# A vision tower of ViT blocks on one core: three token streams instead of one batch, and a convolution by depth chunks

**Profile.** How to read it: one execution, slowest core, us unless ns; L and a number is a source line. 1 busy time by engine, 2 the same in 40 slices (tenths; PEclk the granted TensorE clock), 3 DMA queues, 4 the chain that set the end, 5 groups by cost and what they waited for, 6 DMA issues and landing times.

```text
span 219.7 us, 2960 instructions
## 1 busy us (share of the span) xinstructions
PE 191.9 (87%) x982; PEld 138.5 (63%) x983; DVE 141.3 (64%) x382; ACT 91.8 (42%) x198; POOL 55.1 (25%) x113
## 2 busy tenths in 40 slices
PE   6599999999996989857899799999989998787764
PEld 6478884674784878733488578767645565663332
DVE  0123453547399769784798658836585479998892
ACT  2011238546542774422344125486744221134771
POOL 1146664512416612002000400411003141162100
PEclk9999999999999999999999999999999999999999
DMA  6999999993002993000000000000000000000001
GB/s 151 212 201 257 219 265 236 299 373 149 1 0 41 415 423 126 0 0 0 3 1 0 0 3 0 0 0 1 3 1 0 0 3 0 0 0 0 3 25 36
DMA packets 8634, 18.95 MB, mean 86 GB/s; under 512 B 787, under 2 KB 6291, under 8 KB 7851
## 3 DMA queue, kind: packets, MB, share of 16 engines
q1 hardware_dynamic: 8619, 18.77, 30.4%
HBM read 18.44 MB, written 0.33 MB: 85 GB/s over the span
## 4 chain that ended last, share of the span: by engine, by line
PE 42%; DVE 27%; DMA 8%; ACT 7%; SPq 6%; issue 4%; POOL 3%; DVEq 0%; POOLq 0%; ACTq 0%
PE bank L347 39%; DMA at0p_sb<-in_at0p 8%; PE bank L358 3%; DVE kvb L1388 2%; DVE sc L1226 2%; DVE prod L1224 2%; DVE kvb L1362 2%; DVE S L1364 2%; SPq L305 2%; DVE prod L1242 2%; DVE stats L1178 2%; POOL rstd L1099 2%; SPq L318 2%; SPq L315 1%; ACT hm L1047 1%
## 5 line engine op out<-in xcount | busy, mean ns | idle before, releaser
L347 PE MATMUL bank<-cw_sb,x_sb 120*128 120x256 f32 x180 | 41.0, 381 | 3.0 <-DMA x_sb<-in_xk 1.8
L347 PEld LDWEIGHTS bank<-cw_sb,x_sb 120*128 120x128 f32 x180 | 33.6, 190 | 10.0 <-DMA x_sb<-in_xk 2.6
L347 PE MATMUL bank<-tw,lnT 128*128 128x256 f32 (+1 forms) x108 | 34.3, 452 | 0.9 <-ACT kvb L797 0.6
L1098 POOL TENSOR_SCALAR veps<-mv 128x1 f32<-128x1 f32 (+1 forms) x35 | 10.2, 291 | 91.0 <-DVE mv L1179 90.7
L797 ACT ACTIVATE kvb<-bank 128x256 f32<-128x256 f32 (+3 forms) x43 | 19.2, 448 | 28.7 <-PE bank L347 21.8
L1178 DVE BATCH_NORM_STATS2 stats<-pe 128x6 f32<-128x256 f32 x18 | 7.7, 425 | 34.7 <-ACT pe L797 34.6
L797 ACT ACTIVATE pe<-bank 128x256 f32<-128x256 f32 (+1 forms) x27 | 10.0, 370 | 37.7 <-PE bank L347 34.1
L353 PE MATMUL bank<-ones 128*128 128x128 f32 x162 | 22.1, 293 | 2.4 <-POOL S L1090 1.3
L347 PEld LDWEIGHTS bank<-tw,lnT 128*128 128x128 f32 x108 | 19.0, 190 | 7.4 <-issue 5.3
L1099 POOL TENSOR_TENSOR rstd<-veps,nhalf 128x1 f32<-128x1 f32 (+1 forms) x35 | 22.8, 652 | 2.9
L353 PEld LDWEIGHTS bank<-ones 128*128 128x128 f32 x162 | 20.7, 205 | 4.1 <-POOL S L1090 1.3
(11 more groups left out here) (212 smaller groups left out, 289.0 us busy)
## 6 DMA issues: line engine op xcount, KB each, us to landing
x_sb<-in_xk SPq DMA_DIRECT2D x5, 900.0 KB, 18.0
gu_sb<-in_moe_gu SPq DMA_DIRECT2D x2, 1024.0 KB, 17.4
x_sb<-in_moe_d SPq DMA_DIRECT2D x1, 1280.0 KB, 5.8
tw<-in_tokw SPq DMA_DIRECT2D x2, 512.0 KB, 19.1
tw<-in_tokw SPq DMA_DIRECT2D x1, 1024.0 KB, 25.1
x_sb<-in_ffg SPq DMA_DIRECT2D x1, 1024.0 KB, 7.9
x_sb<-in_ffu SPq DMA_DIRECT2D x1, 1024.0 KB, 10.0
x_sb<-in_ffd SPq DMA_DIRECT2D x1, 1024.0 KB, 12.0
```

The source lines that it names most:

```text
L347: return te.matmul(o, l, r, start=(c == 0), stop=(c == n - 1))
L1098: link(po.tensor_scalar(veps[0:r, i:i + 1], mv[0:r, i, 1:2], EPS, None, ALU.add))
```

**Old kernel.**

- time, median of 3 runs: 222.5 us (221.77 to 223.05)
- the profiled execution: 221.53 us, span 219.7 us
- TensorE busy: 191.9 us, 87%
- VectorE busy: 141.3 us, 64%
- ScalarE busy: 91.8 us, 42%
- GpSimd busy: 55.1 us, 25%
- chain that ended last: TensorE 42%, VectorE 27%, DMA 8%, ScalarE 7%
- loaded from HBM: 18.44 MB

**Task.**

```python
# tokenizer: b = 64 images, 4 windows of 9 patches, C = 256, 8 heads
pe = conv(x, conv_w, stride=14)                      # contraction 588
red = grid.mean over the 9 patches of a window
q = ln(red) @ la_wq;  kv = ln(win) @ la_wkv          # win: all 9 patches
agg = softmax(q * C**-0.5 . k) . v                   # over the 9 patches
local_out = red + agg @ la_proj_w + la_proj_b
cls_out = class token from an attention over the 4 tokens of local_out
h = concat([local_out @ mod_w + mod_b, cls_out])     # (64, 5, 256)
# trunk
h = h + causal_attention(layernorm(h), ternary-like integer weights, 16 heads)
h = h + moe(layernorm(h))       # 8 experts, 2 chosen, width 128; shared of width 256
h = h + causal_attention_rope(layernorm(h))
# last block: activations rounded to 255 levels by row, weights to -1, 0, 1
h = h + bitlinear(silu(bitlinear(layernorm(h), w_gate)) * bitlinear(layernorm(h), w_up), w_down)
```

**Patch.** The patch layout in memory stays. The 4 tokens are regrouped: stream 0 holds tokens 0 and 1, stream 1 holds tokens 2 and 3, stream 2 the class token, and each stream goes through all trunk stages alone, the experts too. Each engine's steps stand in an explicit list in which the steps of the streams alternate; PSUM banks are taken and given back in the order of TensorE's list (`full` and `free`). Patches are loaded by depth chunks of 128 rows (the last has 80) that span all 18 tiles; the nine A tiles are held side by side in five banks and get one chunk after the other. Because a stream's rows lie in two halves of the patch layout, each tile's product is made of two with 64 outputs. The weights of the convolution are issued from ScalarE's queue. In the experts the tokens are now the stationary side and the weights of two experts move (512 columns); the hidden rows are turned ahead of the down product, and the router's coefficient is applied as a per-row scale in ScalarE's copy of the up half, which replaces the products that spread it. Key and value of all tiles are made by one product of 512 columns. The sum over the class token's values is made by products with the identity. Most trunk normalisations move from VectorE to ScalarE, with GpSimd giving the shift. In the last block the row is centred by its mean and rounded from that (the row's inverse deviation cancels in the grid and enters the scales only). The filler products fall from 81 to 53. The trace of the kernel before shows two records for each of them.

```diff
-BLK = [0, 2, 1, 3, 4]
...
+ROWS = (P, P, NB)
+TOKENS = ((0, 1), (2, 3), (4,))
+STREAM = (0, 0, 1, 1, 2)
+PAIRS = (8, 0, 2, 4, 6)
+NQ = len(PAIRS)
...
+TENSOR_ORDER = steps("""
+    cv.0 cv.1 cv.2 cv.3 cv.5 cv.4 cv.6 cv.7 cv.10 cv.8 cv.11 cv.15 cv.12 cv.16 cv.20 cv.17 cv.21 conv.10 cv.22
+    cv.13 cv.9 conv.9 T.0 cv.18 cv.14 cv.23 conv.12 T.1 cv.19 T.2 cv.24 conv.15 T.3 conv.11 sumA.0 kv.0 conv.13
+    T.4 kv.1 conv.14 kv.2 qT.0 T.5 kv.3 q.0 kv.4 T.6 kv.5 T.7 kv.6 T.8 kv.7 T.9 kv.8 T.10 kv.9 clsT.0 conv.16
+    T.11 T.12 conv.17 T.13 gq.0 kv.10 aggT.0 T.14 T.15 proj.0 kv.11 loT.0 kv.12 mod.0 qT.1 kv.13 lnloT.0 q.1
+    kv.14 xT0.0 kv.15 qkv0.0 T.16 qkv0.1 T.17 kv.16 kv.17 yT0.0 ao0.0 xTm.0 gu.0 rt.0 gu.1 aggT.1 proj.1 gu.2
+    loT.1 hT.0 mod.1 lnloT.1 gu.3 hT.1 gs.0 dn.0 xT0.1 qkv0.2 hT.2 qkv0.3 pT.0 gv.0 gu.4 sumB.0 dn.1 hT.3 fold.0
+    dn.2 cls.0 hT.4 dn.3 yT0.1 dn.4 ao0.1 xT0.2 xT1.0 qkv0.4 xTm.1 qkv1.0 gu.5 rt.1 qkv1.1 gu.6 yT0.2 gu.7 hT.5
+    ao0.2 gu.8 hT.6 gu.9 dn.5 xTm.2 hT.7 dn.6 rt.2 hT.8 dn.7 cgu.0 hT.9 dn.8 yT1.0 dn.9 cT.0 cgu.1 ao1.0 cgu.2
+    cT.1 xT1.1 cgu.3 qkv1.2 cT.2 cgu.4 qkv1.3 cdn.0 xTq.0 cdn.1 cT.3 cdn.2 cT.4 cdn.3 cdn.4 ff.0 cfo.0 xT1.2
+    qkv1.4 yT1.1 ao1.1 ff.1 yT1.2 xTq.1 ao1.2 ff.2 ff.3 fT.0 fT.1 xTq.2 ff.4 ff.5 fd.0 fT.2 fT.3 fd.1 fT.4 fT.5
+    fd.2
+""")
+SCALAR_ORDER = steps("""
+    cp.0 cp.1 cp.2 conv.10 conv.9 T.0 cp.3 T.1 conv.12 abs0.0 T.2 cp.4 conv.15 T.3 conv.11 T.4 conv.13 kv.0 kv.1
...
+WARM = {
+    ("cv", 1): 4, ("xTm", 0): 11, ("xT0", 2): 2, ("xT1", 0): 2, ("xT1", 2): 9, ("yT1", 1): 5, ("yT1", 2): 11,
+    ("fg", 1): 2, ("fT", 2): 7,
+}
...
+            load_x(0, (0, 2)).then_inc(ld_xfirst, 16)
+            load_x(0, (2, NPATCH)).then_inc(ld_x[0], 16)
+            for c in range(1, CK):
+                load_x(c, (0, NPATCH)).then_inc(ld_x[c], 16)
+            sp.dma_start(tw[:, :, W_KV:W_P], tokw[:, :, W_KV:W_P]).then_inc(ld_tkv, 16)
...
+            def claim(kind, i):
+
+                b = bank_of(kind, i)
+                if TURN[kind, i]:
+                    te.wait_ge(free[b], TURN[kind, i])
+                for _ in range(WARM.get((kind, i), 0)):
+                    te.matmul(bank[b][:, 0:P], ones[:, :], ones[:, :], start=True, stop=True)
+                return b
...
+            def conv_chunk(n):
+
+                c, k = n // 5, n % 5
+                b = claim("cv", n) if c == 0 else k
+                if n == 0:
+                    te.wait_ge(ld_xfirst, 16)
+                if n == 1 or (c and k == 0):
+                    te.wait_ge(ld_x[c], 16)
+                if k == 0:
+                    te.wait_ge(ld_cw[c], 16)
+                r = DEPTH[c][1] - DEPTH[c][0]
+                tiles = range(2 * k, min(2 * k + 2, NPATCH))
+                for t in tiles:
+                    cols = slice(t % 2 * C, (t % 2 + 1) * C)
+                    for v in range(2):
+                        last = te.matmul(bank[b][v * NB:(v + 1) * NB, cols], xs[0:r, c, v, t, 0, :], cw_sb[0:r, c, :],
+                                         start=(c == 0 and t % 2 == 0),
+                                         stop=(c == CK - 1 and t == tiles[-1]))
+                if c == CK - 1:
+                    last.then_inc(full[b], 1)
...
             def conv(i):
-                if i in X_LOADS:
-                    te.wait_ge(ld_x[X_LOADS.index(i)], 16)
-                if i >= 2:
-                    te.wait_ge(ev["conv"], i - 1)
-                cols = slice(i * P, (i + 1) * P)
-                for c in range(CK):
-                    if i == 0 and c in (0, 2):
-                        te.wait_ge(ld_cw[c // 2], 16)
-                    last = mm(bank[i % 2][:, 0:C], x_sb[0:CP, c, cols], cw_sb[:, c, :], c, CK)
-                last.then_inc(pe_step["conv"], 1)
+                b = claim("conv", i)
+                for c, (first, end) in enumerate(DEPTH):
+                    r = end - first
+                    for v in range(2):
+                        last = mm(bank[b][v * NB:(v + 1) * NB, 0:C], xs[0:r, c, v, i - NPATCH, 1, :], cw_sb[0:r, c, :], c, CK)
+                last.then_inc(full[b], 1)
...
+            def gate_up(n):
+                j, m = n // NQ, PAIRS[n % NQ]
+                b = claim("gu", n)
+                if n in (0, 1, 3):
+                    te.wait_ge(ld_gu[(0, 1, 3).index(n)], 16)
+                read("xTm", j)
+                o = bank[b][:, :].rearrange("p (e g d) -> p e g d", e=2, g=2)
+                for c in range(KC):
+                    last = mm(o, xT[:, c, j * P:(j + 1) * P], gu_sb[:, m:m + 2, :, c, :], c, KC)
+                last.then_inc(full[b], 1)
+
+            def hidden_T(n):
+                b = claim("hT", n)
+                te.wait_ge(hid_ready, n + 1)
+                for e in range(2):
+                    last = te.transpose(bank[b][:, e * P:(e + 1) * P], hid[:, n % 2, e, :], ident)
+                last.then_inc(full[b], 1)
...
+                read("hT", n)
+                for e in range(2):
+                    last = mm(bank[5][:, 0:C], hidT[:, n % 2, e, :], dn_sb[:, PAIRS[q] + e, :], 2 * q + e, NM)
+                if q == NQ - 1:
+                    last.then_inc(full[5], 1)
...
+                    te.wait_ge(cval_ready, layer + 1)
+                    for s in range(T):
+                        last = mm(bank[b][:, 0:P], cprod[:, s, :], ident, s, T)
...
+            def gate(n):
+
+                b = bank_of("gu", n)
+                ve.wait_ge(up_ready, n + 1)
+                if n >= 2:
+                    ve.wait_ge(full[4], TURN["hT", n - 2] + 1)
+                o = bank[b][:, :].rearrange("p (e g d) -> p e g d", e=2, g=2)
+                ve.scalar_tensor_tensor(hid[:, n % 2, :, :], th[:, n % 2, :, :], 1.0, o[:, :, 0, :], ALU.add, ALU.mult
+                                        ).then_inc(free[b], 1)
+
...
+            def centre(j):
+                r, i = ROWS[j], LN["ffn", j]
+                ve.wait_ge(var_ready, i + 1)
+                link(ve.tensor_scalar(xn[0:r, j, :], h[0:r, j, :], mv[0:r, i, 0:1], None, ALU.subtract))
...
+                link(ve.tensor_reduce(amax[0:r, col], xn[0:r, j, :], AX.X, ALU.max, apply_absolute_value=True))
+                link(ve.tensor_scalar(amax[0:r, col], amax[0:r, col], 1.0 / 127.0, 1e-5 / 127.0 * EPS ** 0.5, ALU.mult, ALU.max))
+                ve.reciprocal(sx[0:r, col], amax[0:r, col]).then_inc(fx_ready, 1)
...
+            def ff_grid(k):
+                j, half = k // 2, k % 2
+                r = ROWS[j]
+                ve.wait_ge(hq_ready, VECTOR_COUNT["fs", j])
+                o = hm[0:r, j % 2, half * 512:(half + 1) * 512]
+                ve.tensor_scalar(o, o, sh[0:r, j:j + 1], MAGIC, ALU.mult, ALU.add).then_inc(hv_ready, 1)
...
```

More of the change, by code:

```diff
@@ L33 @@
 CP = 120
+DEPTH = [(c * P, min((c + 1) * P, CONV_K + 4)) for c in range(CK)]
 NPATCH = 9
-X_LOADS = [0, 1, 3, 6, 9, 12, 15, 18]
 NT = 2 * NPATCH
@@ L55 @@
 G_LQ, G_LKV, G_GQ, G_GKV = 0, 2, 4, 6
[L58 to L89, removed]
@@ new lines, in bank_turns @@
+def bank_turns():
+    turns = [[] for _ in range(8)]
+    for kind, i in TENSOR_ORDER:
+        if kind == "ff":
+            named = [("fg", i), ("fu", i)]
+        elif kind == "cv":
+            named = [(kind, i)] if i < 5 else []
+        elif kind == "dn":
+            named = [("acc", i // NQ)] if i % NQ == 0 else []
+        elif kind == "cdn":
+            named = [("acc", 2)] if i == 0 else []
+        elif kind == "cfo":
+            named = [("acc", 3)]
+        else:
+            named = [(kind, i)]
+        for name in named:
+            b = bank_of(*name)
+            if b is not None:
+                turns[b].append(name)
+    return turns
@@ L96 @@
+TURN = {name: n for turns in bank_turns() for n, name in enumerate(turns)}
+STATS = {"stat": "tile", "qst": "q", "clst": "cls", "lo": "lo", "tr": "at0", "clr": "at0", "att0": "moe", "moe": "at1",
+         "att1": "ffn"}
+LN_ORDER = [(STATS[kind], 2 if kind == "clr" else i) for kind, i in VECTOR_ORDER if kind in STATS]
 LN = {k: i for i, k in enumerate(LN_ORDER)}
+ROOT = {k: i for i, k in enumerate(k for k in GPSIMD_ORDER if k in LN)}
 NLN = len(LN_ORDER)
-TRUNK_NORMS = ("at0", "moe", "at1", "ffn")
@@ L100, with counts @@
[L100 to L112, removed]
+BIASED = (("lo", 0), ("lo", 1), ("at0", 0), ("at0", 1), ("at0", 2), ("moe", 0), ("moe", 1), ("moe", 2), ("at1", 0))
+def counts(order):
+    return {step: 1 + [k for k, _ in order[:n]].count(step[0]) for n, step in enumerate(order)}
@@ L242, in vit_tower @@
         ld_dn = sem("ld_dn")
-        ld_ff = sem("ld_ff")
+        ld_ff = [sem(f"ld_ff{i}") for i in range(3)]
+        full = [sem(f"full_bank{i}") for i in range(8)]
+        free = [sem(f"free_bank{i}") for i in range(8)]
         chain = sem("chain")
@@ L280, in vit_tower @@
[L280 to L291, removed]
+        red_added = [sem(f"red_added{w}") for w in range(2)]
+        qn_ready, clsn_ready, lon_ready = sem("qn_ready"), sem("clsn_ready"), sem("lon_ready")
```

(84 more changed lines are left out.)

1630 lines of the change are left out of this document (683 added, 947 removed).

**After the run.** The edit saved 5.8% of the run time.

The changed kernel takes 209.78 us (median of 4 runs, 209.27 to 210.05), against 222.74 us of the kernel before in the same comparison: ratio 0.942, 95% interval 0.9385 to 0.946, so 13.0 us faster. The forecast was 214 us with a range of 205 to 225. Times in this document are medians of all executions of a kernel; ratios and clocks leave out those that took over 1.5% more than its fastest.

The account below looks back on a forecast made before the run. TensorE was taken to bound the kernel: 200.5 us busy plus 6 us idle at the start and 6 behind gave a 212.5 us span, plus 2.8 made 215.3, stated as 214 us, range 205 to 225.

Parts of the forecast that it names:

- The direction and the mechanism: Real TensorE work grows to 186.0 us; filler and idle time behind the front fall; faster by over 0.5%, chance 0.78.
- the normalisations' move to ScalarE and the shorter routing: Behind the front, these steps and interleaved streams leave about 6 of 23.5 us idle; no size of their own.
- Added work: On TensorE, real work rises from 169.8 to 186.0 us; with 14.5 us of filler, busy is 200.5 us.
- The convolution in halves of 64 outputs: 360 records at 135 ns in place of 180, about 48.6 us instead of 41.0, 7.6 us more.
- The 20 turns of hidden rows: In the experts, 20 turns counted as 40 records at 192 ns, 7.7 us more.
- the class values: Summed by ten products with the identity instead of two turns: 16 records more, 3.1 us more.
- Idle time: TensorE idles 6 us at the start and about 6 us behind 30 us, mostly in the last feed-forward block.
- 2.8 us above the span: The measured time was taken to stand 2.8 us above the profiled span, making 215.3 us from 212.5.
- The front: Patches and convolution weights, 6.0 MB, land by 27.6 us; 6 us idle there against 4.3 before, so no gain.
- The way to the other side: Streams wait on each other in the fixed order, idle stays 27.8 us, giving 231 us; slower had chance 0.16.

**Why the prediction was right, and in which terms it was wrong.**

**Main cause.** The change is 13.0 us faster (209.78 us, 0.942 of the time before) above all because the experts of stream 0 run on TensorE while the other engines bring stream 1 through its window attention and its first attention over tokens. With only those experts held until stream 1 was through, and filler put in their place so that the clock stayed full, the kernel took 225.4 us, 1.009 of the kernel before: 15 us back, more than the whole gain; with three of its five pairs of experts held it took 222.7 us. In the traces, idle and filler time of TensorE between its last convolution product and the class token's last product fell from 16.0 to 7.6 us. That 8.5 us is the net against the kernel before. The 15 us is more, because the held kernel stands worse there than the kernel before did (20.3 us idle and filler): the new order turns the window attention's result of stream 1 at 108.7 us, where the kernel before, with keys and values made apart, had its like at 97.3. The experts fill a hole that the new order in part makes.

**The direction and the mechanism were right.** The forecast said that TensorE's real work would grow, that filler and idle time had to pay for it, and that they would do so behind the front, where VectorE's serial attention would lie beside another stream's products. Real work grew by 3.2 us; idle and filler fell by 14.8, all but 0.2 of it behind the front. The second attention is the smaller part of it (15.2 to 10.0 us); holding stream 0's second attention until stream 1's experts were through took 218.7 us, 9 to 10 us more than the changed kernel, up to 1.7 of it filler in the way. The forecast also counted on the normalisations' move to ScalarE and the shorter routing; that these gave anything is not shown.

**Added work was put too high.** The forecast added 16.2 us of real work and reached 200.5 us busy; measured were 3.2 and 187.7. Three sizes were off, together 11.6 of the 13.0 us.
- The convolution in halves of 64 outputs was priced at 135 ns a record, 48.6 us, from the small expert products of that width. It took at most 43.8 us for 360 records, 122 ns each, against 41.0 for 180 full ones. The Trainium skill ("TensorEngine Tiling (Array Packing)", Key Properties) says that tiles operate independently and can execute in parallel. The trace agrees: a record of half the width costs 122 ns where one of full width cost 228 (41.0 / 180).
- A turn of 128 rows was counted as two records, but leaves one. The 20 turns of hidden rows took 4.1 us, not 7.7, and the class values and the remaining turns of attention outputs 4.3 in place of 2.2, 2.1 more and not 3.1.
- One saving was missed: the down products of the class rows, now in two halves side by side, fell from 5.2 to 3.0 us.

**Idle time was put too low.** The forecast kept 12 us, 6 in the first 30 us and 6 behind. Measured were 6.0 and 14.4. It took the interleaving to fill nearly everything behind the front. The last block holds 5.6 us idle (besides 1.8 of filler), about what the forecast allowed. What it left out is 4.9 us idle between the last convolution product and the class token's last product, and 3.2 (besides 6.9 of filler) in the second attention, all of it waits of at most 0.9 us each.

**The nearness of 214 us is in part luck.** The two errors are of opposite sign, 12.8 us too much busy and 8.4 too little idle, and leave the 4.4 us by which the span was missed. A third is small: the forecast put the time 2.8 us above the span, but took the median time of three executions and the span of another one. The execution with the span of 219.7 us took 221.53, 1.8 us more, and after the change it is 2.0 (210.05 and 208.1).

**The front: the number was right, one of its reasons wrong.** The last patches were expected at 27.6 us at 239 GB/s. The last chunk was there at 21.3 us, and all loads together ran at 356 GB/s from 10 to 30 us. TensorE still waited 5.7 us for patches, but nearly all of it for the first ones, 4.98 us, and 0.7 for the last. So the 6 us that were forecast came out, 6.0, for another reason, and that is luck. That the front is no source of the gain held: loading and convolving A by tile groups again, with the rest kept, took 211.9 us, 2 to 3 us more.

**The way to the other side did not happen, but it is real.** The forecast named streams that wait on each other in the fixed order, 231 us. Three runs with the same real work in another order took 235.5 to 243.2 us. Part of that is the order itself, and part is what a long wait brings with it. With 7.1 us idle ahead, the next 16 us had a mean granted clock of 0.60, 0.50 (the 1.2 GHz level) at 112 us and 1.00 again at 124, and the same four records of a product went from 1.10 to 2.04 us. With the experts held in the same place, other filler alone made the difference between 235.5 and 225.4 us: in the slower of the two the clock was 0.59 over 16 us and stream 1's last values were ready 3 us later, and their turn then waited 6.5 us for filler that was in the way. The Trainium skill ("TensorE: Matmul & The Clock Gate", What's actually happening) says that the default state is throttled and that activity releases it; these traces agree, with 0.50 behind the idle time and 1.00 after 12 us in which TensorE was busy for most of the time.

**What else carried the gain.** Eight normalisations moved from ScalarE back to VectorE made 214.0 us, about 4 us more. The trace puts it on one wait: the profiled span was 2.9 us longer, and TensorE stood 2.86 us before the turn of stream 1's rows ahead of its experts, because VectorE's list had their normalisation behind the class rows' scores, for which VectorE itself was idle for 3.2 us. So that loss is a place in a list, and what the move to ScalarE is worth in a good order stays open. Shorter routing, the joined product of keys and values and the centred rows of the last block were not tried by themselves; idle plus filler of the last block hardly moved (7.5 to 7.4 us).

**What to carry to other kernels.**

Where one engine has most of the work and another a long serial chain between two of its stages, split the rows into streams so that one stream's heavy stage lies beside the other's chain; here 20 more turns were a small price (4.1 us) for a stretch in which TensorE was 91% busy (52.12 of 57.05 us, 2.6 of it filler). Read the worth of it from idle and filler together, cut at the same events in both kernels, and not from busy time. When one step is undone to find its worth, look in the trace for where the loss sits: here the place in a list was the whole of what looked like the worth of a step. And add the work by counting records of the very kind in the trace, as a turn and a product of one size are not the same.

**What the runs showed of the hardware that had not been expected.**

- Two products of 64 outputs in the two halves of the columns cost 5 to 7% more than one of 128, not twice as much: 43.1 us as one group, or 43.8 as the sum of two lines, against 41.0.
- Loads with patch rows of 4.6 KB ran at up to 426 GB/s in a slice of the page, where the kernel before, with rows of 0.5 to 1.5 KB, reached at most 265 in the first seven; packets fell from 8634 to 5406 for about the same 18.8 MB. Row length is only a part of it: with the patch rows cut to 1 to 1.5 KB again and the rest kept, four slices read 317 to 349 GB/s with 9263 packets. What gave the rest (128 patch rows at a time in place of 120, or the convolution weights in another queue) was not tried apart.
- 22 filler products (5.1 us) did not protect the clock: behind them lay 3.55 us of idle time, and the clock was 0.59 on average over the next 16 us. With 32 of them there, which left 1.31 us idle, and 2 to 6 more ahead of most later steps, the mean clock was 0.999. Which of the two did it was not tried apart.
